# A twelve-layer decoder on one core: epsilon inside the aggregation of the norms' statistics, and new engine orders

## The chip, the cores and the metric

The kernel runs on one core of a Trainium2 chip. The metric is the device time of one launch in microseconds, the median of several runs. The engines are TensorE (PE), VectorE (DVE), ScalarE (ACT), GpSimd (POOL) and SyncE (SP, which only issues DMAs here).

## The reference, cut to what matters

`x` has 64 batches of 64 tokens of 128 features, and `ctx` is a second input of the same shape. Twelve layers are added to `x`, each on its normalised input:

```python
def _layernorm(x, axis=-1, eps=1e-05):
    m = jnp.mean(x, axis=axis, keepdims=True)
    v = jnp.var(x, axis=axis, keepdims=True)
    return (x - m) / jnp.sqrt(v + eps)
x = x + _L0_attn_ref(_layernorm(x, axis=-1), L0_attn_bv_q, L0_attn_bv_k, L0_attn_bv_v)
...
x = x + _L3_ffn_ref(_layernorm(x, axis=-1), L3_ffn_gate_w, ...)
```

Two of the layers, the kernel's `moe` (9 networks of 128 to 512 to 128) and `ffn` (6 such networks), are mixtures of experts that are computed for every token. The other ten are attentions and smaller feed-forward layers; some of them hold norms of their own (of the keys and of the queries in `mha`, of the attended values in `lin`, of the input again in `ttt`).

## The kernel before

The 4096 tokens are 16 **units** of 256 tokens (two tiles of 128 tokens), named a to p. A unit lives in one of four **slots** with its own SBUF buffers and two PSUM banks: a, e, i, m in slot 0, b, f, j, n in slot 1, and so on. All weights stay in SBUF. All data is float32.

Each engine has a fixed list of **stages** that every unit goes through (`STAGES`, line 32): 139 on PE, 82 on ACT, 119 on DVE, 21 on POOL. `ORDER` (from line 72) holds, for each engine, a string with one letter for each stage that is executed: the letter names the unit whose next stage the engine takes. So PE's string has 16 x 139 = 2224 letters, in lines of 112. An engine never takes a stage out of this order. If the next stage's input isn't ready, the engine waits on a semaphore, and all that is queued behind it waits too. Stages that depend on each other are linked by these semaphores (`u.done(stage)`), whatever engine they are on.

The stages of the experts on PE are `moe_h..`, `moe_y..`, `ffn_h..` and `ffn_y..` (lines 842 and 852): plain matmuls, eight 128-column products into a result and four 256-column ones into the hidden layer for each network. ACT applies SiLU (`moe`, line 928) or ReLU (`ffn`, line 1824), DVE adds the result to `x` (line 877). The activation functions of the other layers are Exp (lines 683, 740, 921, 1025, 1148, 1340, 1462, 1468, 1474), Tanh (522, 1020, 1021, 1220), Ln (1465) and Gelu (1620). ACT holds one table at a time: the compiler puts a table load ahead of an activation whose function the present table lacks.

A **norm** is a chain over four engines: DVE takes the statistics of `x` (`bn_stats`, line 405: for each tile and token, count, mean and summed squares of the even and of the odd elements, six values) and aggregates them to mean and variance (`bn_aggr`, line 409). POOL adds epsilon (line 417) and, once its own result is there, raises it to the power -1/2 (line 419). DVE subtracts and scales (line 434), PE transposes (line 446), ACT copies to SBUF (line 454). POOL does 15 such pairs for each unit, 240 in all (`rstd_pool`), besides four additions of biases and two other powers for each unit. On POOL they too stand in the order that its string sets.

Of the kernel before, what the change touches and what calls it, by code (L numbers as in the profile page):

```python
# [10 lines left out]
P = 128  # L11
# [66 lines left out]
abbcabcaabcaadadacabbabdebdbbdcbeedcdbbdbebcbcebcbcdbdecbecdcbdebcebecdcfccecefdcfceecdccefcefcecdcedcfdfcdccded  # L78
fdefefdecdefgfddefefgegededdeefdefgedefefegededfefgfdfgefdegdeggeeddfeffddgffgfefefgfgfedffefegfdfhfgfeffghfhfgf
efefhfgfhfgfghgfhefeegfhfefhfhgefgeghgfgfhgegghhfgeggfhgfgheghghgfgegfghgheghhfggggehfhgefghghfhgghefgehghghfghf  # L80
hhhgfhefhhghehgehhhfhgffgehfhhfhffgeffghhhhfghfhehehhfhgfgefhehgeeeeghfegfeehgeghefgegfehfffehgfgghfhgeghgeghhgg
ggehghegeeefghhfefefghghhhfhhhfghhfhhfhgggghggfheefefhefhefeefefgheggfhfhfefhhggehhgfefgfeffgfffehfehfghfhgfefgf
feeffhgefefgfehfhefhgefeghjeehegehgejghjggeehjeegejgeegeejegjghehejegjigjghhhgjgigijgjghgjhihhgihgjghgigjigjhgjh
# [36 lines left out]
liljljijljijkikiljlillkmkjmmkjmmllkkmjmkllmjmlmlkmjkljkmkkmjlkjmlkjllnmlknnmnlknlnkmnklmnmknnmlnklmmmlllknmnmmkl  # L120
nmlkomnoooonmloolomnooonnmnoomlonmonmnlmomnnnlmmomlmnoomolmnmomoommmnoloolmmnopmppmpmopmpponmpmppopppommmpommmpo
npmoopmonmppmpooomnmnoponpppopnnommnpomomnmnonopnomnomnnpmmonnpoomonpmnoonmnmpomnompomnnopoomopopopononopmpmpmmp
npoopmonpopompnpnpopopnmpmoonpmpmoponomppnmnnommppoopomonnpnmppmpmpopmnnpnppmooonmmmmnppoopnmpoopomonnopmpnmnppn
omnonpmonpmopmpnopnmnpmpoopnponppopnooonopnpnnoppnoppopnopnmopnponpopnoppnpononpppppnnnpnnpnpnppnnpnpnnpnnpponpn""",
    "pool": """
ababccdaabdbcdcdabcadaabbaababcabaccbbbcddaccbdcddacadcdbdbaaadcacbabbbdcbccdceecdddeefdfdfefggfgghhghhffefhefee
ffggfegfgeehefghhgggehhfhfghefhfefhgfgefeehehgggeghhhgjjhjjhiiiijkkkikllllkijliiijjjiikijkjkkjiliklkjkjlllilkikl
jijililikkjjijjkkkjllkmmklmllmlnnlmnnooonomommmppmppmmmopnoomnonnoonmomnopnpnoppmmpmpopmonpmpooonnopponnnpppnppn""",
    "sync": """
abaacbbdccddfeffgheegghhijiikjjlkkllmommpnooppnn""",  # L130
# [197 lines left out]
class Slot:  # L328


    def __init__(self, nc, ctx, s):
# [12 lines left out]
        self.stats = sb("stats", [P, 4, 6])  # L344
# [241 lines left out]
def ctx_dve(k, dve, u):  # L586
# [3 lines left out]
    for j in range(TILES):  # L590
        last = v.bn_stats(sl.stats[:, 2 + j, :], sl.b0[:, tok(j)])
# [1508 lines left out]
```

## Time and profile before

| | us |
|---|---|
| median of 3 runs (1948.82 to 1958.24) | 1953.05 |
| the profiled execution | 1958.55 |
| its span, first to last instruction | 1956.7 |
| PE busy | 1826.1 |
| DVE busy | 1342.6 |
| ACT busy | 1041.4 |
| POOL busy | 350.1 |

The profiled execution lasts 1.85 us longer than its span, and 0.3% longer than the median. Busy time is the union of the instructions' times on an engine. "PEclk" is the share of TensorE's full clock that was granted: 1.0 is 2.4 GHz, 0.5 is 1.2 GHz, and a value between is a mean over a stretch with both; over the whole span it is 0.964.

### The profile page before, as it was taken

The numbers are of one execution on the slowest core, as the hardware profiler recorded it, in microseconds if no ns is written. First come the engines' busy times: TensorE is split into PE (matmuls) and PEld (weight loads), VectorE is DVE, ScalarE is ACT, GpSimd is POOL, SyncE is SP. The second block draws the span as 40 slices with busy tenths as digits, with TensorE's granted clock in tenths as the row PEclk, the third lists the DMA queues.
The fourth block names the chain that finished last, engine by engine and source line by source line (L and its number), as shares of the span: only waits on it lengthen the run. The fifth ranks groups of instructions, "written<-read, shape, count | busy, mean of one in ns | idle before, by whom it ended". The sixth has DMA issues, their size and how long they took to land.

```text
span 1956.7 us, 41016 instructions
## 1 busy us (share of the span) xinstructions
PE 1826.1 (93%) x16342; PEld 1518.0 (78%) x16342; DVE 1342.6 (69%) x4491; ACT 1041.4 (53%) x2236; POOL 350.1 (18%) x646
## 2 busy tenths in 40 slices
PE   5999998899999998889999999888999999997999
PEld 4698866678888886658888878656888897775888
DVE  6725687867755668886775466897686566788764
ACT  2556663533366774554246676554335767855432
POOL 3101112321101111232200011222221011122220
PEclk8899997989999998899999999998999999998999
DMA  7000000000000000000000000000000000000000
GB/s 294 2 1 1 1 2 2 2 12 12 18 1 7 1 1 1 2 7 7 23 7 7 1 1 1 2 2 7 12 18 7 1 7 1 2 1 1 2 4 9
DMA packets 11280, 23.91 MB, mean 12 GB/s; under 512 B 1232, under 2 KB 9936, under 8 KB 10704
## 3 DMA queue, kind: packets, MB, share of 16 engines
q1 hardware_dynamic: 11088, 21.28, 3.0%
q8 instruction: 129, 2.11, 0.5%
q14 instruction: 63, 0.52, 0.1%
HBM read 19.18 MB, written 2.10 MB: 11 GB/s over the span
## 4 chain that ended last, share of the span: by engine, by line
PE 78%; DVE 15%; ACT 5%; issue 1%; POOL 1%; DMA 0%; SPq 0%; DVEq 0%
PE ps L852 21%; PE ps L842 19%; PE ps L642 2%; PE ps L446 2%; PE ps L1319 2%; PE ps L821 2%; PE ps L1327 2%; PE ps L657 1%; PE ps L649 1%; PE ps L1435 1%; PE ps L1605 1%; PE ps L1444 1%; PE ps L1590 1%; DVE t L1362 1%; PE ps L1598 1%
## 5 line engine op out<-in xcount | busy, mean ns | idle before, releaser
L928 ACT ACTIVATE e<-ps,w_moe 128x256 f32<-128x256 f32 x576 | 237.4, 475 | 150.5 <-PE ps L842 148.1
L852 PE MATMUL ps<-w_moe,e 128*128 128x128 f32 x2304 | 300.6, 276 | 2.4 <-ACT e L928 2.2
L852 PEld LDWEIGHTS ps<-w_moe,e 128*128 128x128 f32 x2304 | 282.0, 191 | 19.3 <-issue 7.5
L417 POOL TENSOR_SCALAR rstd<-mv 128x2 f32<-128x2 f32 x240 | 55.3, 230 | 1291.5 <-DVE mv L409 983.2
L842 PE MATMUL ps<-yT,w_moe 128*128 128x256 f32 x1088 | 274.3, 383 | 0.3 <-DVE x L877 0.3
L877 DVE SCALAR_TENSOR_TENSOR x<-ps,w,x 128x128 f32<-128x128 f32 x384 | 115.4, 344 | 159.9 <-PE ps L852 158.8
L842 PEld LDWEIGHTS ps<-yT,w_moe 128*128 128x128 f32 x1088 | 191.2, 190 | 27.4 <-issue 5.9
L852 PE MATMUL ps<-w_ffn,e 128*128 128x128 f32 x1536 | 202.3, 277 | 0.5 <-DVE e L1838 0.5
L852 PEld LDWEIGHTS ps<-w_ffn,e 128*128 128x128 f32 x1536 | 189.7, 192 | 9.7 <-issue 5.1
L842 PE MATMUL ps<-yT,w_ffn 128*128 128x256 f32 x704 | 179.8, 386 | 0.4 <-DVE x L877 0.4
L419 POOL TENSOR_TENSOR rstd<-rstd,powers 128x2 f32<-128x2 f32 x240 | 175.6, 732 | 20.0
L454 ACT COPY yT<-ps 128x256 f32<-128x256 f32 x176 | 64.9, 373 | 157.6 <-PE ps L446 157.1
L1824 ACT ACTIVATE e<-ps,w_ffn 128x256 f32<-128x256 f32 x192 | 79.8, 471 | 114.8 <-PE ps L842 109.9
L842 PEld LDWEIGHTS ps<-yT,w_ffn 128*128 128x128 f32 x704 | 125.5, 192 | 19.3 <-issue 5.7
L434 DVE TENSOR_SCALAR y<-x,mv,rstd 128x128 f32<-128x128 f32 x352 | 109.6, 354 | 30.4 <-POOL rstd L419 29.8
L1838 DVE TENSOR_SCALAR e<-ps,w_ffn 128x256 f32<-128x256 f32 x192 | 83.5, 477 | 35.2 <-PE ps L842 34.9
L446 PE MATMUL ps<-w_const,y 128*128 128x128 f32 x352 | 72.1, 293 | 20.2 <-DVE y L434 19.0
L405 DVE BATCH_NORM_STATS2 stats<-x 128x6 f32<-128x128 f32 x352 | 84.4, 282 | 3.0 <-DMA x<-x_dram 0.2
L928 ACT ACT_TABLE_LOAD x63 | 80.8, 1283 | 1.1
L446 PEld LDWEIGHTS ps<-w_const,y 128*128 128x128 f32 x352 | 44.7, 148 | 45.5 <-DVE y L434 30.2
L474 DVE TENSOR_TENSOR x<-x,ps 128x256 f32<-128x256 f32 x112 | 46.6, 416 | 45.4 <-PE ps L1607 9.2
L714 DVE TENSOR_REDUCE t<-ps 128x16 f32<-128x1024 f32 x32 | 39.1, 1222 | 28.4 <-PE ps L642 28.1
(360 smaller groups left out, 3617.5 us busy)
## 6 DMA issues: line engine op xcount, KB each, us to landing
w_moe<-w_moe_dram SPq DMA_DIRECT2D x1, 4711.0 KB, 17.4
w_ffn<-w_ffn_dram SPq DMA_DIRECT2D x1, 3152.0 KB, 27.3
ctxv<-ctxv_dram SPq DMA_DIRECT2D x16, 136.0 KB, 2.3
x<-x_dram SPq DMA_DIRECT2D x16, 128.0 KB, 2.3
ctxT<-ctxT_dram SPq DMA_DIRECT2D x16, 128.0 KB, 2.3
out_dram<-x SPq DMA_DIRECT2D x16, 128.0 KB, 1.7
w_lha<-w_lha_dram SPq DMA_DIRECT2D x1, 1088.0 KB, 19.4
w_const<-w_const_dram SPq DMA_DIRECT2D x1, 818.5 KB, 4.4
```

Source lines behind the costliest of these rows:

```text
L405: last = v.bn_stats(sl.stats[:, j, :], sl.x[:, j, :])
L417: now = k.pool_step(g.tensor_scalar(sl.rstd[:, at:at + count], sl.mv[:, at:at + count, 1], EPS, None, ALU.add))
L419: g.tensor_tensor(sl.rstd[:, at:at + count], sl.rstd[:, at:at + count], k.minus_half[:, 0:count], ALU.pow).then_inc(u.signals(stage), 1)
L434: last = v.tensor_scalar(sl.y[:, j, :], sl.x[:, j, :], sl.mv[:, j, 0:1], sl.rstd[:, j:j + 1], ALU.subtract, ALU.mult)
L446: last = k.nc.tensor.transpose(sl.b0[:, tok(j)], sl.y[:, j, :], k.ident)
L454: k.nc.scalar.copy(sl.yT[:, :], sl.b0[:, 0:SLOT_TOKENS]).then_inc(u.signals(f"{name}_yT"), 1)
L842: last = mm(sl.ps[:, (e + second) % 2, (f % 2) * 256:(f % 2 + 1) * 256], w[f"W1_{IN_TURN[name][e]}"][:, f * P:(f + 1) * P], sl.yT[:, :], s ...
L852: last = mm(out, sl.e[:, f * 256 + j * P:f * 256 + (j + 1) * P], w[f"W2_{IN_TURN[name][e]}"][:, f * P:(f + 1) * P], start=(f == 0), stop=( ...
L877: last = v.scalar_tensor_tensor(out=sl.x[:, j, :], in0=sl.ps[:, e % 2, tok(j)], scalar=weight(j), in1=sl.x[:, j, :], op0=ALU.mult, op1=ALU ...
L928: last = a.activation(sl.e[:, f * 256:(f + 1) * 256], sl.ps[:, (e + h) % 2, (f % 2) * 256:(f % 2 + 1) * 256], ACT.Silu, bias=bias_of(w["b1 ...
L1824: last = a.activation(sl.e[:, f * 256:(f + 1) * 256], sl.ps[:, e % 2, f * 256:(f + 1) * 256], ACT.Relu, bias=bias_of(w["b1"], IN_TURN["ffn ...
L1838: last = v.tensor_scalar(sl.e[:, f * 256:(f + 1) * 256], sl.ps[:, (e + 1) % 2, (f - 2) * 256:(f - 1) * 256], bias_of(w["b1"], IN_TURN["ffn ...
```

## The change

The statistics buffer of a tile grows from six to nine values. The last three are a third group for the aggregation, beside the even and the odd elements: count 0, mean 0, and a sum of squares of 128 times epsilon. They are written once, by POOL at the start. The aggregation then gives a variance that has epsilon in it, and POOL's line 417 with the wait behind it is dropped: the power reads the variance from `mv` itself. Everything else that is computed stays.

All five strings of `ORDER` are new: `pe`, `act`, `dve`, `pool` and `sync`. They have the same letters as before, each the same number of times, in another order. The lists of stages are the same. Cut to the first four lines of PE's string and all of SyncE's:

```diff
 ORDER = {
     "pe": """
-abababcdabaccbaadcababacdbabbadaabcdbcabbdcadccababdcdbdacbaaadadccdabbdbabacbaaaacacacdbabbaabababcbabababababa
-babababababababacabacacbabbdacabadbcbcbcacdcabcbccbacbcdcabcbcabccdcdcdaccabcdbaaddcbacdcbcacdbcacdcdcdcdadcdadc
-dcdcbcdbdadbdadcdcdabdbacabadbcadaadadbabdddadcadbdbdcdadcbdabcabdbcdcbabcbcabbbcbcadbdbaaacbdacabdbaddcccdcdcdc
-bcdccccddcbbcdbbcdbabaacadcddddadaaddddcdadccccdcabdbabbacdabdbabbaadcccbcdadbaaddcabdcababacadabcabaaacabbababa
+ababbacdababcabacbababacdbacadbaacbbabdcaabadcbccbaabaadcdcbaabcabababcdaaabaabaabcabaabcacacbabacacacaaccaadbab
+acdacacbababbabababaabcbcbababdcbbcababdabcbcabcabbacababccdbbdabcaccdbacbaccccbdcabdcabcdcaccadacbcbaaaabcdccdd
+cadbabaaccabcabcdabdbdacddcadbdccbddcacddaabacadcbbaabddbbbcddbddcbdabdaabdbcdaddcadabdacbadcbdbdadcaccbadcdacbd
+bacdcbadabcccbcbaaacaacadadacdabadabadababaabcadcbdababaacaabacacadadcbcdebcdcdbbeebbdedebbcbcecbebcddbebeecbccb
...
     "sync": """
-abaacbbdccddfeffgheegghhijiikjjlkkllmommpnooppnn""",
+aaabcbbccdddefeeffghgghhiiijkjjkklllmnopnnmmoopp""",
 }
```

The rest of the diff, whole:

```diff
@@ -341,7 +341,7 @@
         self.c = sb("c", [P, 1024])
         self.d = sb("d", [P, 1024])
         self.e = sb("e", [P, 1024])
-        self.stats = sb("stats", [P, 4, 6])
+        self.stats = sb("stats", [P, 4, 9])
         self.mv = sb("mv", [P, 4, 2])
         self.rstd = sb("rstd", [P, 16])
         self.t = sb("t", [P, 128])
@@ -402,7 +402,7 @@
     else:
         dve.wait_ge(k.x_loaded[u.s], 16 * (u.round + 1))
     for j in range(TILES):
-        last = v.bn_stats(sl.stats[:, j, :], sl.x[:, j, :])
+        last = v.bn_stats(sl.stats[:, j, 0:6], sl.x[:, j, :])
     now = k.dve_step(last)
     dve.wait_ge(k.dve_step.sem, now)
     for j in range(TILES):
@@ -414,9 +414,7 @@
     g, sl = k.nc.gpsimd, u.sl
     yield stage
     pool.wait_ge(*u.done(given))
-    now = k.pool_step(g.tensor_scalar(sl.rstd[:, at:at + count], sl.mv[:, at:at + count, 1], EPS, None, ALU.add))
-    pool.wait_ge(k.pool_step.sem, now)
-    g.tensor_tensor(sl.rstd[:, at:at + count], sl.rstd[:, at:at + count], k.minus_half[:, 0:count],
+    g.tensor_tensor(sl.rstd[:, at:at + count], sl.mv[:, at:at + count, 1], k.minus_half[:, 0:count],
                     ALU.pow).then_inc(u.signals(stage), 1)
 
 
@@ -588,7 +586,7 @@
     yield "mha_kstats"
     dve.wait_ge(*u.done("mha_ctx"))
     for j in range(TILES):
-        last = v.bn_stats(sl.stats[:, 2 + j, :], sl.b0[:, tok(j)])
+        last = v.bn_stats(sl.stats[:, 2 + j, 0:6], sl.b0[:, tok(j)])
     now = step(last)
     v.tensor_tensor(mha_values(sl)[:, 0:MHA_D].rearrange("p e b h -> p b h e"),
                     sl.b1.rearrange("p (b h e) -> p b h e", b=SLOT_BATCHES, e=MHA_D),
@@ -696,7 +694,7 @@
     yield "mha_inner_stats"
     dve.wait_ge(*u.done("mha_q"))
     for j in range(TILES):
-        last = v.bn_stats(sl.stats[:, j, :], sl.b0[:, tok(j)])
+        last = v.bn_stats(sl.stats[:, j, 0:6], sl.b0[:, tok(j)])
     now = step(last)
     dve.wait_ge(step.sem, now)
     for j in range(TILES):
@@ -1073,7 +1071,7 @@
     yield "lin_inner_stats"
     dve.wait_ge(*u.done("lin_attended"))
     for j in range(TILES):
-        last = v.bn_stats(sl.stats[:, j, :], sl.b0[:, tok(j)])
+        last = v.bn_stats(sl.stats[:, j, 0:6], sl.b0[:, tok(j)])
     now = step(last)
     dve.wait_ge(step.sem, now)
     for j in range(TILES):
@@ -1739,7 +1737,7 @@
     yield "ttt_inner_stats"
     dve.wait_ge(*u.done("ttt_y"))
     for j in range(TILES):
-        last = v.bn_stats(sl.stats[:, j, :], sl.y[:, j, :])
+        last = v.bn_stats(sl.stats[:, j, 0:6], sl.y[:, j, :])
     now = step(last)
     dve.wait_ge(step.sem, now)
     for j in range(TILES):
@@ -2012,6 +2010,8 @@
                 nc.gpsimd.memset(k.minus_half, -0.5)
                 nc.gpsimd.memset(k.half, 0.5)
                 for sl in k.slots:
+                    nc.gpsimd.memset(sl.stats[:, :, 6:8], 0.0)
+                    nc.gpsimd.memset(sl.stats[:, :, 8:9], P * EPS)
                     nc.gpsimd.memset(sl.g[:, :], 0.0)
                     nc.gpsimd.memset(sl.wT, 0.0)
                     nc.gpsimd.memset(sl.w[:, :, :], 1.0)
```

## Rows read from the trace of the kernel before

**Rows 1.** The page, parts 1 and 2 (tenths of 40 equal slices).

```profile
PE 1826.1 (93%) x16342; PEld 1518.0 (78%) x16342; DVE 1342.6 (69%) x4491; ACT 1041.4 (53%) x2236; POOL 350.1 (18%) x646
...
PE   5999998899999998889999999888999999997999
...
PEclk8899997989999998899999999998999999998999
```

**Rows 2.** Busy time by stretch, cut where slots enter or leave expert stages.

```profile
core 0: us, PE busy (x) PEld busy (x) DVE busy (x) ACT busy (x) POOL busy (x), PEclk, DMA share, GB/s
0.00:81.80 81.80, 58.84 (x495) 42.56 (x496) 58.59 (x166) 25.34 (x50) 21.97 (x72) 0.77 0.46 177
81.80:229.70 147.90, 145.19 (x1092) 129.48 (x1093) 65.28 (x256) 93.40 (x199) 12.43 (x25) 1.00 0.00 1
229.70:270.50 40.80, 39.70 (x374) 33.36 (x373) 33.83 (x102) 26.73 (x54) 9.14 (x17) 1.00 0.01 2
270.50:401.50 131.00, 109.48 (x1252) 77.65 (x1250) 109.43 (x342) 67.08 (x152) 31.66 (x50) 0.88 0.01 4
...
751.90:878.60 126.70, 104.04 (x1245) 73.22 (x1243) 109.90 (x338) 66.91 (x151) 32.85 (x51) 0.91 0.01 4
...
914.70:1189.20 274.50, 269.33 (x2156) 235.27 (x2157) 169.46 (x585) 145.65 (x304) 35.09 (x72) 1.00 0.02 7
...
1237.90:1361.20 123.30, 99.27 (x1212) 71.51 (x1210) 107.44 (x323) 62.35 (x138) 32.03 (x48) 0.92 0.01 4
1361.20:1394.50 33.30, 33.21 (x272) 27.63 (x270) 19.86 (x82) 11.37 (x33) 6.64 (x13) 0.89 0.03 10
...
1665.50:1736.00 70.50, 66.49 (x601) 54.94 (x600) 53.48 (x178) 50.93 (x110) 15.81 (x26) 1.00 0.00 1
1736.00:1810.10 74.10, 61.89 (x701) 46.00 (x699) 64.21 (x202) 38.90 (x88) 18.30 (x31) 0.93 0.01 2
...
1866.60:1956.70 90.10, 86.74 (x601) 78.60 (x600) 47.20 (x181) 24.22 (x68) 9.40 (x18) 1.00 0.02 7
```

**Rows 3.** Groups of instructions on GpSimd, over the whole span.

```profile
L419 POOL TENSOR_TENSOR rstd<-rstd,powers 128x2 f32<-128x2 f32 x240 | 175.6, 732 | 20.0
L417 POOL TENSOR_SCALAR rstd<-mv 128x2 f32<-128x2 f32 x240 | 55.3, 230 | 1291.5 <-DVE mv L409 983.2 <-DVE mv L598 148.6 <-DVE mv L1080 73.6
```

**Rows 4.** Group of the aggregations on VectorE, over the whole span.

```profile
L409 DVE BATCH_NORM_AGGREGATE mv<-stats 128x2 f32<-128x6 f32 x352 | 43.7, 165 | 6.1
```

**Rows 5.** VectorE in order of time, short operations of rising width.

```profile
702.59 0.17 DVE L1245 TENSOR_TENSOR c<-b 128x8 f32<-128x8 f32 x1
702.79 0.17 DVE L1245 TENSOR_TENSOR e<-c,b 128x16 f32<-128x16 f32 x1
703.00 0.19 DVE L1245 TENSOR_TENSOR c<-e,b 128x32 f32<-128x32 f32 x1
```

**Rows 6.** Who waited for whom, PE: engine line, microseconds, times, longest.

```profile
PE ps L446 <- DVE y L434: 19.0, 17, 3.5
...
PE ps L1422 <- DVE c L1529: 7.6, 5, 3.2
```

**Rows 7.** Who waited for whom, VectorE, same columns.

```profile
DVE y L434 <- POOL rstd L419: 29.8, 44, 1.1
```

**Rows 8.** Groups of table loads on ScalarE, over the whole span.

```profile
L928 ACT ACT_TABLE_LOAD x63 | 80.8, 1283 | 1.1
...
L740 ACT ACT_TABLE_LOAD x20 | 25.7, 1283 | 0.3
```

**Rows 9.** ScalarE in order of time, around one table load.

```profile
305.43 0.31 ACT L1463 ACTIVATE a<-ps,w_mls 128x64 f32<-128x64 f32 x1
305.75 1.28 ACT L1465 ACT_TABLE_LOAD   x1
307.04 0.26 ACT L1465 ACTIVATE a<-a 128x64 f32<-128x64 f32 x1
```

**Rows 10.** Table loads in the stretch 1665.5 to 1736, ScalarE, by line.

```profile
L928 ACT ACT_TABLE_LOAD x6 | 7.7, 1283 | 0.1
...
L1025 ACT ACT_TABLE_LOAD x1 | 1.3, 1283 | 0.0
...
L1340 ACT ACT_TABLE_LOAD x1 | 1.3, 1283 | 0.0
```

**Rows 11.** The start, in order of time: buffer settings, first constant use.

```profile
0.72 0.11 POOL L2012 MEMSET powers<- 128x16 f32 x1 [0.29 <-POOLq L2078]
...
5.21 1.92 POOL L2025 COPY a<-w_const 128x16 f32<-128x16 f32 x12 [2.67 <-DMA w_const<-w_const_dram]
...
5.91 0.33 DVE L2049 TENSOR_TENSOR t<-t,w_bin 128x1 f32<-128x1 f32 x2 [5.91 <-ACT a L2038]
```

More of the change, by code:

```diff
@@ L79 @@
[L79 to L83, printed above, removed]
@@ new lines @@
+fgfgfefdddgfefegddgfdgdfdegdgeggefefefdegdegddfgegeegefggdgfegfdfgdeggfgfgdefggdfggdgegfhefgghfhgfefggffhegegehe
+ffeehghggffhgfghhgggfgfhfhegfhgheffeeghgfhgehhfgfeeffgheghhhghfgfhehhheghgehhehhfhgeghhffhhfgehehghfehfhgfhgfhgg
+ehhfhghghghfhgehfhgghhgfhghfhgefghfhgeeeefhgeffheehefeeeehgffhgfghfheghefgeghghefefefeheheffeegfghgihgffggfigfig
+ffhfihfighhffifgighfhghijiihghhhiigihijjghihgigjgiijhhgigjijiggijigjhjggigigiihgjhighjihijijihihijigjijgiijigihi
+gjhijhjijghjhggihhjhjijijijihigjijihijijijijijijihjjhjihjigjjhghigigjgijjkihjjijhikjhkjijihjhjjhkjjikhjihjkhkhhh
@@ new lines @@
+ihkhikjkjhhikhikjhhkjkihjiihhkihkikkhhiiihhikijlkkkijikiljlkkikjklkjklkikkjiljklkkjkjlkikliklikijkikjkiklkjklkjk
+lklkikjkjljkkjjklklkjkljiijjiilkjkiljlliiklkilkljlkllilklklijklklijlkllkiljklkjlijjlljlkljkljilklklklkkillkkllkj
+klklkljlljikjlikjilkljijikikjillilikiiijkklkiklikikljililjiijilijilikikikikljiljkmkkllkjjmljlkmllkljkjllkjlkljll
+jjkjjlklmjklmkjkkjlljjmkkmkjlkjjkmklklmlklmkllkkjmkjmkjkjmmklkljlljmjklmjmlmnlkklmnkmkmkmknlmolmlmnmlnmoommlmmnn
+lmmlmnmonnmlmolmmlnmlonlonmnlolomomnllmllmnolnlmnmomlmnlnmnmnmlonolmmlmlmmnnnonmnolnonomnmnolnonmnmnomnonlonnmln
@@ new lines @@
+monomomolmlolnlmonponmononopnpnmnmoponnpnmnmpnpnonmnpmpoponomonompmmpmnppoonmmopnompmnopopnonomonpopnppoonpmoono
+popnpnpompnpppnopmopmnpppopnpnnpopnpomppopnopmmnommpppmnnmpnpnpopnpopnpopnpompmmnnpopmonmppomponnmnnpmpnopnpompm
+omppomoonmnpnpononmnnpoponmoppoppnopopnpnpmpppmomonmpmmpnopomonomopnpmmmoonmnmnpmnmpmpnpmpnpnopnmomonomnmnonopop
+pnnopmpnpmponpmomnmompnopnpnopnnpnonopnpnonoopopppoopopopopopopopopopopopopopopopopopoppopopopop""",
+    "act": """
+abbaababacbcabccadabdbdcaabdabcbaacdacaabababbababaadcbacacbaabccaaccacacbbadabbacabbcababadabcbcbcbaababcacdcba
@@ new lines @@
+cdbabcbcadccaacdaacdbaaacabacbdabdcdadcbcbdcadabdddcaaabcdbacbbadbcbdbdbbadadacabacdbcdbdbacdaabcbbaacdcdcccccba
+baaccdadddbababbbcacacbadcdbcddbcbecbeedebdcbecbccdebceedbdbdecdedcddcedbdccdebdeeeedebdcdeeecddfcfeeffdeedcfcee
+fceefdefdeddcdfefefeefcfdfdffefdceefedfdfffgffggfgfdeefgedfgdeffgdgfeffegfegddgffeggffegedegegegedeeggfgfeggfdef
+ggffggfeegfhehghfeghfegfhfffgefghefgghfhfgegffghgeheefhffehghghhhfhfgehgehehehehgfghfhffghfhghehgggefhhgggfhghgf
+hfhfggheghhefhgeffeegggfhhhhggeffhheghggggfiiifhihgfighghghhighhhiihjijhijgjigghhijihijgiiighjghijiiiijhjhiigjih
@@ new lines @@
+ijjhhjhjhjgijijjiijhiijjihijjhhhjijiigijjhjjkhikhijkjikjijhkhhikijkjikjhjihkkiiikihiiikkikikklklijlkjklkjkijklij
+kkljiiikkjlkkljkkjilkikjjljjkjkljijiikijliklkljklllllilklkijlkjkiljlkijijkllkljljklklkkkkklklkjljlikjjkijlilklkl
+ikikikjkljklijljiljkikkkllkljmljljkkllkmllkklljlmljlmkjklklmjklllmkklmljmklkmljlmllmmnmkmlnmmnlmlnlmmomlonmomnmo
+mlnlmnlomolnmnolmonlmnmnmnmlnnmnomnonnomlnmonmomnnoononomomolmnmnooonpnpmpmpnnmopnnmopmnopnmpnmomnmmpompmopoonpn
+mponpopnpopmonnpppnpopmoopnopmpnpmnnpnpnmnmpnpmnompopnonpopmnmpnopomnpmpmonnnpopnmmppomommnonponpoonnpoopopopnpp
@@ new lines @@
+nppppmnommopnnpomopopmonompnppnmnoppooononppmpppnomooppopnpponoopoppopopopopopop""",
+    "dve": """
+abababbaabababcabcababcabcdabcabcddcabcdcdaccdabdbacdcdaabdacdbabaabadcaabdbbcbbaabcacccaccbcacdcacbabaaabaaaabc
+aaabaadaaaabcdbabaacbabbacbabdbcaabdaddbcababaabbacdbaaabcacddcdbdbbcbcacadacbabcadcccaabcbcaabccdaabcbbacbabdaa
+ababcdabcbcaaadccaabbaabcdbabcacabbccbbdacacaaacdcbabacabccbbaadaaabbdbaddacdcddabcbcabdbaddacbbacbcbacbcabddabd
+dacdcedbdebecbdecbecebedbbcecbecedbebcbdbebcecdcdbebdccbccedcdcebcdddbedcddcbedcebcecbdedececdbeddebecdbdfddcffc
@@ new lines @@
+fccfcefdfdfecfdfddfecdfdfdcefcedcfdddfecdfdefffddcddeedfcffecfcfdeefecedgedfdgedgefggegddgdfgeeggegfeegdgeddddfg
+eedfegdfgeedffeegfdggedgffdfefgefgefgefdggedegfefefegfdffgfffdfeegeeffdgehffhhhfeehfhefhgefhfhehehfhgfhefefgehfe
+ggeeghfffhgegffgffeegegfhgfghhgehefgfgeeggehehhghfeffhhggfefghfgeeehgfgffefheegeggffhgffgfgefhfgeeehggggfhgfffhh
+fheggffghfhehgefghhgefhefhgffheggfhhhhfehggehhgheghfgegghefghegfggghihiifgigifighifgihgigifgihfhighifhghighhgjij
+hjgjiggjjgjhihjghggijijgijghhjhjgihiiighjiihggjhhijhihhgjhhihjjjhghjhhjijgjjhhhjhihhihjijiihijhghhiijihghighigih
@@ new lines @@
+ikijkikihkihjkkhihihkijkhkkikihjjkihkhjikihjjhijkijhijkihijihkijikhkikhijlikiklkkjllkjlljklijijlikljllijjlkjilii
+iijkjlikjjjklijlkijijijkijlijijklkiljkiljiikkklkillilkliiklikikjijkkjlkjkkjlkjkijkkjjilkikijljkkkjijljkkjkjkijkl
+kikiklkjjjljliliikikljkijlkllikjjklkilkjklijlkikjllilklkikljikjkiljkllijkilkkijklljkmkjlmjlkmklmkjmkjlkljljlkjlk
+lkljkljlmkmkkkjmlmlkmkljmkklkjllklmjlmklkllkmlkljjlmllkjlmllklljkmjlmmnlmknnlnnlklmklmmnlomnomlmnolonnlnolmonlon
+llmolnloomollllnoonmlollnlmnnnomlnnnolnmnlnmmomnooommmnmmomnoolmmommonmolmmllmpommppmnpppnpmmpopppmnmpmpnnmnopmn
@@ L125 @@
+nmnmnpmponmnmnmpmnopnnpnnponppnpponnpnpnnmoompomnnmmnooponpnnmoomonmopmonoonopmmnnmpnomopmmommnnoopnpmopnmnmpnno
+mppnopnpmpoopmpnonmpmpmmpnpmnpnoopnpmnompnopmnonmnnppnonmpopnopnomnpnpmpmnpopopoppmpmnmommoomnonoonppnpmppnonomn
+ponpompopnnmnonopnopmponpoomopppmpnoponpppooooppmnoppmppnopopnopnopnopoopnoppopoopooppppnopopopopopopopopopopmop""",
     "pool": """
-ababccdaabdbcdcdabcadaabbaababcabaccbbbcddaccbdcddacadcdbdbaaadcacbabbbdcbccdceecdddeefdfdfefggfgghhghhffefhefee
-ffggfegfgeehefghhgggehhfhfghefhfefhgfgefeehehgggeghhhgjjhjjhiiiijkkkikllllkijliiijjjiikijkjkkjiliklkjkjlllilkikl
@@ L128 @@
-jijililikkjjijjkkkjllkmmklmllmlnnlmnnooonomommmppmppmmmopnoomnonnoonmomnopnpnoppmmpmpopmonpmpooonnopponnnpppnppn""",
+ababccababddccadbdcaaaababaabdabcbcacbbcaabcbcaacaacabdbdcdbbbdeebdcdbceedcccdcedcfffdfdfdddegdeegdeggeefefgffef
+efhhfhfhegefgghgeeeffgegeggffffhghfhhhghgiihgggihigjjghijjhhjhhhihihikkikikijiijjklljiljljjjiiklkikiijkkikkkjjil
+lkjljjlkkjlljmlmkkklkklmmllmnnllloonlnloonmommmpmpmpmpnnnnpnmnomnoonommnoppopompmmnnppmpnonnmonppnooppooopppopop""",
     "sync": """
-abaacbbdccddfeffgheegghhijiikjjlkkllmommpnooppnn""",
+aaabcbbccdddefeeffghgghhiiijkjjkklllmnopnnmmoopp""",
```

42 lines of the change are left out of this document (2 added, 40 removed).

## The prediction

> **What bounds the kernel now.** I read the page's busy times first. PE is busy for 1826.1 of 1956.7 us, the next engine for 1342.6 [rows 1]. So PE sets the end wherever it is fed, and only two things can be won: PE's idle time (130.6 us) and the time in which its clock is granted at the lower of its levels (the mean share is 0.964). The page's strip shows that neither is spread evenly. PE falls to 7 or 8 tenths in a few slices, and the clock falls in the same slices [rows 1].
>
> What these slices are I read from PE's order. I put each letter's stage beside it and call a slot "in experts" while its last PE stage is one of an expert network. After the start (60 letters before the first expert stage) the old string has 438 letters with no slot in experts, in four blocks (letters 290 to 414, 845 to 967, 1405 to 1520, 1984 to 2057), 603 with exactly one, and 1123 with two or more. The semaphore signals in the trace give the time of each block, and the table of busy time by stretch is cut there [rows 2]. For each stretch I take as **lost** its length less PE's busy time, plus PE's busy time times (1 less the granted clock):
>
> The start, 0 to 81.8, loses 22.96 + 58.84 x 0.23 = 36.5 us. The four stretches with no slot in experts lose 34.7, 32.0, 32.0 and 16.5, together 115.2 us of 455.1, or **0.263 us for each of 438 letters**. Seven stretches with mostly one slot in experts (first, worst and last but one are shown) lose 17.4 us of 327.7, on 391 letters, **0.0445 each**. The other five, mostly with two or more (first, third and last are shown), lose 19.5 us on 1340 letters, **0.0146 each**. The sum is 188.6 us. The reason shows in the same rows: with no slot in experts DVE is busy for 109.4 of 131.0 us and PE's instructions are many and short; with two, DVE is busy for 65.3 of 147.9 [rows 2]. Four units in short-stage layers at once starve PE. Expert matmuls, which need little of DVE, are the filler.
>
> **Part 1, the order.** I count the new string in the same way: 53 letters at the start, then 161 with no slot in experts (75 of them in one block near the end, letters 1987 to 2062, where the last units run out of company as before), 1013 with one and 997 with two or more. So the change takes three quarters of the starved blocks in the middle apart and lays them beside one unit's experts. At the old rates: 36.5 for the start, kept; 161 x 0.263 = 42.3; 1013 x 0.0445 = 45.1; 997 x 0.0146 = 14.6. That is 138.5 us lost in place of 188.6: **-50.1 us**. The weak factor is 0.0445, for it must now carry 1013 letters. The stretches behind it range from 1.1 us in 40.8 (the first) to 3.7 in 33.3 (the worst) [rows 2].
>
> **Part 2, what mixing costs on ACT.** The new ACT string puts SiLU more often between Exp, Ln and Gelu. Walking the old string with a table that holds SiLU and Tanh, one with Exp and Tanh, one with Gelu and Tanh and one with Ln gives 192 loads, exactly what the groups of the trace add up to (63 ahead of line 928 and so on) [rows 8]. The new string gives 237: **45 more loads**, 1.283 us each, 57.7 us more of ACT's time. ACT has room (1041.4 us busy), so they cost only where PE waits for the delayed result. Bounds: nothing, and 57.7 us. Nearest row: the one-slot stretch 1665.5 to 1736 holds 13 loads [rows 10] and loses 4.0 us for every reason together [rows 2], at most 0.31 each. I take 0.3: 45 x 0.3 = **+13.5 us**.
>
> The row around a load shows the activation ahead ending at 305.74, the load from 305.75 to 307.03 and the next activation at 307.04 [rows 9]. "ScalarE: Activation LUTs" of the Trainium skill (What ACT_TABLE_LOAD costs) has about 1283 ns for the load and a drain of about 1380 ns with it, 2.66 us for a switch, and advises to group work by table set; no idle time of a drain's length is in this row. By that page of the Trainium skill 45 switches would take 120 us of ACT's time in place of 57.7.
>
> **Part 3, the norms.** POOL's addition takes 230 ns and the wait behind it 20.0 us / 240 = 83 ns; the power is kept at 732 [rows 3]. So each of 240 chains is 0.31 us shorter, 75 us off POOL, which is idle for four fifths of the span. On the path this counts where PE waits for line 434: 17 waits, 19.0 us [rows 6], 17 x 0.31 = 5.3 us. The widest bound is DVE's: 44 waits for the power ahead of line 434 [rows 7], 44 x 0.31 = 13.6 us, if every one reached PE. Fewer waits will be left when the starved blocks go, so I take **-4 us**. The lower end is 0.
>
> The aggregation reads nine values, not six; it takes 165 ns [rows 4]. No row has nine. Short DVE operations hardly grow with width: 8 elements 0.17 us, 16 also 0.17, 32 0.19 [rows 5]. Three more would be a few ns, 352 x 3 ns = 1 us on an engine that isn't the bound: nothing. The far end, a second pass over the data, doubles it: 352 x 165 ns = 58 us of DVE time, and 0.33 us in each chain, which would eat the 0.31. The nearest rows speak against it.
>
> Edits that I cost at nothing: eight more buffer settings at the start, about 0.1 us each, ahead of what DVE waits for. POOL's settings begin at 0.72 us, while the first constants land at 5.2 and DVE first starts at 5.9 [rows 11]; three us of cover are left. The power now waits for DVE itself, where the addition did, so nothing new queues on POOL. SyncE's string moves each slot's reload of `x` closer behind its store; should it wait there, the next unit's context load queues behind it, but the DMA share in the middle is 0.01 to 0.03 [rows 2], and these loads are wanted only when a slot turns over. They would cost if a slot started its next unit late.
>
> **Sum.** -50.1 + 13.5 - 4 = -40.6 us. On the profiled execution's 1958.55 that is 1918.0; this execution is 0.3% above the median 1953.05 of the runs, so the forecast for the median is **1912.5 us**, 2.1% faster. Its own range is 1895 to 1935. The end is PE still; late next is DVE in what is left of the starved blocks.
>
> **Rivals.**
>
> *Mixing is free.* One unit's experts fill all holes and the loads are hidden: -50.1 - 5.3, and 1953.05 - 55.4 = 1898, down to 1875 if the one-slot stretches also lose less than before. For it: the first one-slot stretch loses 1.1 us in 40.8 [rows 2]. Against it: 45 more loads.
>
> *The waits only move.* A static order hides a chain only by the letters that stand inside it. Between `mls_gates` and `mls_arg_psum`, where PE waited 7.6 us at line 1422 [rows 6], the median is 8 letters in both strings; ahead of the transposes of `lin` it falls from 7 to 5. If the short hops stall PE beside an expert unit as they did without one, the order gives nothing: about 1950 us, no change.
>
> *Every load is on the path.* 57.7 us against 54.1: 1957 us, no change either. A full 1.283 us each is four times what the nearest stretch allows. By the 2.66 us of the Trainium skill's page "ScalarE: Activation LUTs" (What ACT_TABLE_LOAD costs), all of it on the path, the time would be 2019.
>
> *One expert unit isn't enough filler* (the slower side). With three units in short-stage layers beside one in experts, that one also waits: its own matmuls follow one another through ACT and DVE, whose queues are full of the other three. If the 1013 one-slot letters lose half of the starved rate, 0.13 each, they lose 132 us and not 45: +87, and the kernel takes 1912.5 + 87 = 1999 us. It turns slower from (45.1 + 40.6) / 1013 = 0.085 a letter on. The worst of the seven stretches had 3.7 us on 38 letters, 0.097 [rows 2], so this isn't remote.
>
> *The change doesn't do what it says:* the two-pass aggregation above gives back the 4 us at most, inside every case's range.
>
> **How the numbers follow.** Forecast 0.42, mixing free 0.20, waits only move 0.14, loads on the path 0.08, not enough filler 0.16. The predicted time is the first one's, 1912.5. The range runs from 1875, the low end of the free case, to 1962, past both cases of no change and the first part of the slower one; what is left out is most of the last case and a little below, under 0.2. A measurement of this kernel can tell about 0.5%, 10 us, from no change. Faster by more: 0.42 + 0.20 and a little of the moved waits, 0.64. Within: 0.19. Slower: 0.17.
>
> **What the profile after would show.** PE's strip without the 7s and 8s in its middle, and the clock near 1.0 there; one low block near the end that stays. ACT's table loads 237. Line 417 gone, 240 powers at about 730 ns; the aggregation at 165 to 175 ns. PE's idle time near 90 us and lost time near 150. Wrong would be: lost time of 0.085 us or more for each one-slot letter, an aggregation near 330 ns, or PE waiting for ACT at lines 852 and 842 by tens of us, behind table loads.

## The result and the profile after

| | before | after |
|---|---|---|
| median | 1955.35 us (4 runs) | 1910.13 us (4 runs, 1909.45 to 1911.80) |
| ratio to before | 1 | 0.9766 (95% interval 0.9749 to 0.9783) |
| profiled execution, span | 1956.7 us | 1910.0 us |
| mean granted clock | 0.964 | 0.977 |

The kernel is 2.3% faster; 1912.5 us had been forecast. All ratios compare fast executions alone: left out as slow are one of 3006.61 us (mean granted clock 0.551) of the first experiment and one of 1977.98 us of the old order with Tanh, whose trace is read for counts only. With two lines fewer ahead of them, most lines have moved up by 2: the norm's subtraction is line 432 (434 before), its power 417 (419), the transposes 444 (446), SiLU 926 (928). The page after, its lines of busy time, of PE's tenths and of the clock, answers to [rows 1]:

```profile
PE 1807.6 (95%) x16342; PEld 1506.6 (79%) x16342; DVE 1341.4 (70%) x4491; ACT 1100.6 (58%) x2281; POOL 294.3 (15%) x414
...
PE   6899989989999998999999999999999999988999
...
PEclk7799999989999999999899999999999999999999
```

Of the four low blocks of PE's strip the three in the middle are gone. The clock's row keeps two single 8s in its middle; they are the stretches from 381.5 and from 907.8, which have no slot in experts. PE itself is 18.5 us shorter busy for the same 16342 instructions, since less of its work falls at the lower clock: busy time times 1 less the mean clock falls from 65.7 to 41.6 us. PE's idle time falls from 130.6 to 102.4 us.

The busy time by stretch, as in [rows 2], cut where the number of slots in expert stages changes in the new order (the `logits` and `wT` stages of an expert layer count as expert stages). The stretches from 381.5, 720.6, 907.8 and 1695.3 have none, those from 229.4, 1115.1 and 1197.6 have one, the last mostly two or more:

```profile
core 0: us, PE busy (x) PEld busy (x) DVE busy (x) ACT busy (x) POOL busy (x), PEclk, DMA share, GB/s
0.00:76.40 76.40, 55.84 (x431) 41.26 (x432) 53.94 (x155) 23.04 (x47) 16.91 (x62) 0.71 0.48 189
229.40:332.30 102.90, 93.66 (x963) 74.38 (x963) 79.27 (x250) 77.93 (x149) 17.24 (x22) 1.00 0.01 4
381.50:402.90 21.40, 16.80 (x142) 12.73 (x142) 17.27 (x65) 6.61 (x25) 10.29 (x10) 0.76 0.07 22
720.60:751.60 31.00, 26.61 (x241) 18.85 (x240) 24.76 (x81) 15.43 (x32) 3.62 (x6) 0.89 0.01 1
907.80:933.90 26.10, 23.89 (x320) 18.05 (x318) 20.03 (x52) 10.63 (x17) 4.23 (x5) 0.80 0.05 17
1115.10:1191.60 76.50, 71.89 (x748) 59.39 (x747) 58.74 (x184) 58.89 (x110) 14.53 (x16) 1.00 0.01 3
1197.60:1272.70 75.10, 72.38 (x624) 58.86 (x625) 52.39 (x180) 52.16 (x107) 12.75 (x16) 0.98 0.02 5
1695.30:1768.70 73.40, 61.02 (x539) 44.52 (x540) 66.25 (x216) 40.92 (x91) 16.98 (x22) 0.95 0.00 1
1768.70:1907.10 138.40, 137.76 (x1243) 120.33 (x1241) 87.03 (x324) 52.26 (x132) 18.96 (x23) 1.00 0.01 3
```

Lost time (length less PE busy, plus PE busy times 1 less the clock) no longer comes in blocks of more than 30 us: the stretches at 381.5, 720.6 and 907.8 lose 8.6, 7.3 and 7.0 us. The one at 1695.3, the last units without company, loses 15.4 us, as the old one did there (16.5). The one-slot stretches at 229.4 and 1115.1 lose 9.2 and 4.6. Cut at every change of the number of slots, on both sides:

| | before: letters, lost us, each | after: letters, lost us, each |
|---|---|---|
| start | 60, 36.5 | 53, 36.8 |
| no slot in experts | 438, 115.2, 0.263 | 161, 39.1, 0.243 |
| one | 603, 24.0, 0.040 | 1013, 44.9, 0.044 |
| two or more | 1123, 13.1, 0.012 | 997, 17.3, 0.017 |
| sum | 188.7 | 138.1 |

The lost time fell by 50.6 us, the span by 46.7. The prediction had 138.5 lost for the order by itself, and with its loads and norms 148 for the whole change; it used 0.0445 for a one-slot letter. It had PE's idle time near 90 us, where it is 102.4.

GpSimd's and VectorE's groups, where [rows 3] and [rows 4] had 732, 230 and 165 ns:

```profile
L417 POOL TENSOR_TENSOR rstd<-mv,powers 128x2 f32<-128x2 f32 x240 | 172.4, 721 | 1300.3 <-DVE mv L409 962.7 <-DVE mv L1078 150.4 <-DVE mv L596 104.0
```

```profile
L409 DVE BATCH_NORM_AGGREGATE mv<-stats 128x2 f32<-128x9 f32 x352 | 46.6, 174 | 6.1
```

The addition is gone, the power takes what it took, and three values more cost an aggregation 9 ns. Two of the table loads' groups (the count over all of them is 237) answer to [rows 8], and then the waits of PE and of VectorE to [rows 6] and [rows 7]:

```profile
L926 ACT ACT_TABLE_LOAD x90 | 115.5, 1283 | 1.6
...
L738 ACT ACT_TABLE_LOAD x21 | 26.9, 1283 | 0.4
```

```profile
PE ps L444 <- DVE y L432: 10.9, 19, 1.7
...
PE ps L850 <- ACT e L926: 8.4, 12, 1.4
...
PE ps L1420 <- DVE c L1527: 3.0, 3, 2.2
```

```profile
DVE y L432 <- POOL rstd L417: 21.4, 34, 0.8
```

PE waits for the norms' result for 10.9 us and not 19.0. Grown is the wait for SiLU's result at line 850, 8.4 us where it was 2.2 (line 852 before):

```profile
PE ps L852 <- ACT e L928: 2.2, 3, 0.8
```

### The profile page after: what moved, and what is told of

Its sections match the earlier page's. It is cut to its first block, busy times and chain, and to the rows that moved or that the text cites. A ratio compares the mean times of both kernels' runs of the same rounds, so it can differ in the third digit from the quotient of the medians.

```text
span 1910.0 us, 40829 instructions
## 1 busy us (share of the span) xinstructions
PE 1807.6 (95%) x16342; PEld 1506.6 (79%) x16342; DVE 1341.4 (70%) x4491; ACT 1100.6 (58%) x2281; POOL 294.3 (15%) x414
## 4 chain that ended last, share of the span: by engine, by line
PE 80%; DVE 9%; ACT 8%; issue 1%; DMA 0%; POOL 0%; SPq 0%; DVEq 0%; ACTq 0%
PE ps L850 22%; PE ps L840 18%; PE ps L444 2%; PE ps L640 2%; PE ps L1317 2%; PE ps L1442 2%; PE ps L655 2%; PE ps L1325 2%; PE ps L1596 2%; PE ps L647 1%; PE ps L1603 1%; ACT e L926 1%; PE ps L819 1%; PE ps L1433 1%; PE ps L1271 1%
## 5 line engine op out<-in xcount | busy, mean ns | idle before, releaser
L417 POOL TENSOR_TENSOR rstd<-mv,powers 128x2 f32<-128x2 f32 x240 | 172.4, 721 | 1300.3 <-DVE mv L409 962.7
L850 PE MATMUL ps<-w_moe,e 128*128 128x128 f32 x2304 | 309.7, 278 | 8.8 <-ACT e L926 8.4
L840 PE MATMUL ps<-yT,w_moe 128*128 128x256 f32 x1088 | 279.8, 385 | 2.1 <-DVE x L875 1.3
L1822 ACT ACTIVATE e<-ps,w_ffn 128x256 f32<-128x256 f32 x192 | 80.3, 471 | 83.8 <-PE ps L840 82.6
L432 DVE TENSOR_SCALAR y<-x,mv,rstd 128x128 f32<-128x128 f32 x352 | 107.6, 351 | 22.5 <-POOL rstd L417 21.4
L926 ACT ACT_TABLE_LOAD x90 | 115.5, 1283 | 1.6
L444 PE MATMUL ps<-w_const,y 128*128 128x128 f32 x352 | 70.5, 288 | 12.0 <-DVE y L432 10.9
L712 DVE TENSOR_REDUCE t<-ps 128x16 f32<-128x1024 f32 x32 | 39.1, 1221 | 27.0 <-PE ps L640 26.9
L409 DVE BATCH_NORM_AGGREGATE mv<-stats 128x2 f32<-128x9 f32 x352 | 46.6, 174 | 6.1
## 6 DMA issues: line engine op xcount, KB each, us to landing
w_moe<-w_moe_dram SPq DMA_DIRECT2D x1, 4711.0 KB, 17.3
```

The costliest lines, as they stand in the source:

```text
L417: g.tensor_tensor(sl.rstd[:, at:at + count], sl.mv[:, at:at + count, 1], k.minus_half[:, 0:count], ALU.pow).then_inc(u.signals(stage), 1)
L432: last = v.tensor_scalar(sl.y[:, j, :], sl.x[:, j, :], sl.mv[:, j, 0:1], sl.rstd[:, j:j + 1], ALU.subtract, ALU.mult)
L444: last = k.nc.tensor.transpose(sl.b0[:, tok(j)], sl.y[:, j, :], k.ident)
L840: last = mm(sl.ps[:, (e + second) % 2, (f % 2) * 256:(f % 2 + 1) * 256], w[f"W1_{IN_TURN[name][e]}"][:, f * P:(f + 1) * P], sl.yT[:, :], s ...
L850: last = mm(out, sl.e[:, f * 256 + j * P:f * 256 + (j + 1) * P], w[f"W2_{IN_TURN[name][e]}"][:, f * P:(f + 1) * P], start=(f == 0), stop=( ...
L926: last = a.activation(sl.e[:, f * 256:(f + 1) * 256], sl.ps[:, (e + h) % 2, (f % 2) * 256:(f % 2 + 1) * 256], ACT.Silu, bias=bias_of(w["b1 ...
```

## The experiments

Each run is compared with runs of the kernel before on the same chip; "ratio" is to those.

**The norm alone, and the order alone.** First epsilon in the aggregation with the old strings:

```diff
-    now = k.pool_step(g.tensor_scalar(sl.rstd[:, at:at + count], sl.mv[:, at:at + count, 1], EPS, None, ALU.add))
-    pool.wait_ge(k.pool_step.sem, now)
-    g.tensor_tensor(sl.rstd[:, at:at + count], sl.rstd[:, at:at + count], k.minus_half[:, 0:count],
+    g.tensor_tensor(sl.rstd[:, at:at + count], sl.mv[:, at:at + count, 1], k.minus_half[:, 0:count],
```

> The norm part alone: epsilon in the aggregation, POOL only forms the power, all five strings of the order as before. By the prediction's sum the norms are worth -4 us (0 to -5.3 on PE's path, -13.6 if every wait of VectorE reached PE): about 1951 us where before is 1955. Rival 'the norms are most of the gain': near 1910. Rival 'the two-pass aggregation eats it': 1955 or more; the trace of after has 174 ns for an aggregation, which already speaks against it.

Measured: ratio 1.0022 (1.0012 to 1.0032), 1957.64 us against 1952.44. Then the new strings with the old norm, the same diff the other way round in the kernel after:

> The order part alone: the five new strings, with the old norm (POOL adds epsilon, waits, forms the power). If order and norm add up as the prediction has it, this kernel takes 4 us more than after: about 1914. Rival 'the new order was made for the short chain': its letters ahead of the transposes are fewer, so all of the 0.31 us in each of 240 chains can reach PE, up to 74 us; a tenth to a third of that would be 1917 to 1935.

Measured: ratio 0.9848 (0.9825 to 0.9870), 1925.54 us. Its executions spread from 1918.55 to 1927.96 us. So the order alone, with the table loads that it brings, gives 1.5%, 30 us (25 to 34), and the norm edit gives 0.82% of 1955 us, 16 us, once the order is there (the two intervals together allow 11 to 21), but nothing (by the interval a loss of 2 to 6 us) without it. Who waited for whom, VectorE for the power and PE for the subtraction, old strings with the short chain:

```profile
DVE y L432 <- POOL rstd L417: 15.6, 28, 0.8
```

```profile
PE ps L444 <- DVE y L432: 17.6, 16, 3.2
```

and new strings with the long one:

```profile
DVE y L434 <- POOL rstd L419: 43.5, 62, 1.5
```

```profile
PE ps L446 <- DVE y L434: 18.4, 27, 1.9
```

In the old order VectorE's wait falls from 29.8 to 15.6 us, and PE's from 19.0 only to 17.6: the time that VectorE is spared isn't on the path. In the new order the old chain makes VectorE wait for 43.5 us in 62 places and PE for 18.4; with the short chain these are 21.4 and 10.9. The difference of PE's waits, 7.5 us, is half of the 16. All of PE's idle time in the one-slot stretches falls from 49.4 to 43.4 us, and what they lose by the clock from 5.0 to 1.4.

**A shorter chain still.** The power is replaced by a product of constants in the new and in the old order:

```diff
-    g.tensor_tensor(sl.rstd[:, at:at + count], sl.mv[:, at:at + count, 1], k.minus_half[:, 0:count],
-                    ALU.pow).then_inc(u.signals(stage), 1)
+    g.tensor_tensor(sl.rstd[:, at:at + count], k.small[:, 0:count], k.small[:, 0:count],
+                    ALU.mult).then_inc(u.signals(stage), 1)
```

> The kernel after with the power in the norms replaced by a product of two constants (what is computed changes: every norm is scaled by 0.09). The chain of a norm is shorter by about another 0.5 us (a small POOL operation takes about 0.22 us, the power 0.72). Theory 'in the new order PE stands behind the norms': the first 0.31 us were worth 15 us there (1925.5 against 1910), so the next 0.5 us is worth 5 to 15 us: 1895 to 1905. Rival 'the new order was fitted to the short chain and what is left waits on other things': within 3 us of 1910.

> The same in the old order: epsilon in the aggregation and the power replaced by a product of constants (every norm is scaled by 0.09), 0.8 us shorter a chain than before. The first 0.31 us gave nothing there (1957.6 against 1952.4). Theory 'the old order has room ahead of the transposes': again nothing, 1948 to 1958. Rival 'the norms bound the starved stretches': 0.5 us in some 60 chains of these stretches and more, 1925 to 1940.

The operation is 0.51 us shorter, as its group on GpSimd in the new order shows:

```profile
L417 POOL TENSOR_TENSOR rstd<-powers 128x2 f32<-128x2 f32 x240 | 50.7, 212 | 1391.0 <-DVE mv L409 1033.5 <-DVE mv L1078 157.1 <-DVE mv L596 109.7
```

Measured: new order 0.9781 (0.9760 to 0.9802), 1912.44 us, no faster than after. Old order 1.0005 (0.9985 to 1.0025). VectorE's wait for the power's result in the new order is 6.7 us in 22 places here, after 43.5 and 21.4, but PE's wait for the subtraction is still 9.0 us, after 18.4 and 10.9. So the addition costs the new order 16 us, but with the power alone a chain shorter still wins nothing in it, and in the old order no shortening wins anything.

**Table loads.** At line 926 (928) Tanh is computed in place of SiLU. Beside Exp it brings no load of its own: the traces show 67 loads in all and 69, for 192 and 237.

```diff
-ACT.Silu,
+ACT.Tanh,
```

> The kernel before with Tanh in place of SiLU in the moe networks. This changes what is computed, on purpose: Tanh is in every table that the other activations use, so by the count over ACT's string the table loads fall from 192 to 67, 125 fewer, at the same duration of an activation. At 0.3 us on the path for each load (the prediction's price): 37 us faster than before, about 1918. Rival 'loads are hidden': within 5 us of before. Rival 'every load is on the path': 1.283 x 125 = 160 us faster.

> The kernel after with the same replacement of SiLU by Tanh (what is computed changes as in the run before this one). By the count the table loads fall from 237 to 69, 168 fewer. At 0.3 us each: 50 us faster than after, about 1860, and 54 to 58 us faster than the old order with Tanh, since both now have the same loads: the gain of the order without the price of mixing. Rival 'loads are hidden': within 5 us of after, and 45 us faster than the old order with Tanh. Rival 'every load is on the path': 215 us faster.

Measured: old order 0.9976 (0.9961 to 0.9992), new order 0.9724 (0.9698 to 0.9749). In the old order 125 loads fewer give 0.24%, 5 us (2 to 8). In the new one 168 fewer give 0.9766 - 0.9724, 0.42%, 8 us (2 to 14). (The 12.7 us quoted in a later expectation is the difference of two medians from different chips; the ratios are the better measure.) That is 0.04 and 0.05 us for a load, and by the intervals below 0.1 in both. The gain of all the change is 2.34% with SiLU and 2.52% with Tanh: what mixing costs through table loads is their difference, 3.5 us, with intervals that reach from below 0 to about 10.

Why so little: ACT in order of time, in the kernel after. A load doesn't wait for the data of its activation: each of the 236 loads behind another instruction begins within 0.03 us of that one's end. Here it runs from 507.06 to 508.34, while VectorE still works on `d`, and the activation begins at 509.34:

```profile
507.06 1.28 ACT L681 ACT_TABLE_LOAD   x1
509.34 1.06 ACT L681 ACTIVATE d<-d 128x1024 f32<-128x1024 f32 x1 [1.00 <-DVE d L714]
```

Where ACT is behind, load and activation stand in line, and a load delays the result in full:

```profile
319.18 1.28 ACT L1338 ACT_TABLE_LOAD   x1
320.47 0.63 ACT L1338 ACTIVATE c<-c 128x512 f32<-128x512 f32 x1
321.12 1.28 ACT L926 ACT_TABLE_LOAD   x1
322.41 0.84 ACT L926 ACTIVATE e<-ps,w_moe 128x256 f32<-128x256 f32 x2
323.27 1.28 ACT L1338 ACT_TABLE_LOAD   x1
```

Of the 213 loads of the kernel after that stand first in a stage, 16 are over before the stage's input is there, 55 are under way when it comes, and 142 begin when it's there already. Even these only matter where PE has nothing else queued. Then one that puts loads into the worst place, between the networks of one unit:

```diff
-ACT.Silu,
+ACT.Gelu if e == 4 else ACT.Silu,
```

> The kernel after with Gelu in place of SiLU in the fifth network of moe (what is computed changes). Gelu lies in another table: by the count 253 loads in place of 237, and the loads stand between networks of the same unit. At the price that the Tanh runs give for a load in the new order (12.7 us for 168, 0.08 each): +1 us, 1911. At the prediction's 0.3: +5 us, 1915. Rival 'every load is on the path': +20 us, 1930.

Measured: ratio 0.9835 (0.9797 to 0.9870), 1923.75 us. That is 0.69%, 13.5 us for 16 loads more, 0.84 us each (0.4 to 1.3 by the intervals), several times the average price. All 16 stand at line 926, most of them ahead of the fifth and the sixth network. PE's wait for SiLU grew:

```profile
PE ps L850 <- ACT e L926: 11.0, 16, 1.4
```

from 12 waits to 16. This is 2.6 us, and all of PE's idle time grows by 4.7; most of the rest is the granted clock, 0.971 in the profiled execution where after had 0.977. A likely reading is that a unit's own networks follow one another through ACT, so that a load there is on the path, and next to other units' Exp it mostly isn't; it isn't shown load by load. All three theories that were written down for this run missed (1911, 1915, 1930).

**VectorE's load.** The multiplication of the queries in `lha` is left out, 32 times 0.70 us, in the old and in the new order:

```diff
-        now = step(v.reciprocal(inverse, total))
-        dve.wait_ge(step.sem, now)
-        v.tensor_tensor(half_of, half_of, spread(inverse, 2, 64), ALU.mult).then_inc(u.signals(f"lha_qn{j}"), 1)
+        v.reciprocal(inverse, total).then_inc(u.signals(f"lha_qn{j}"), 1)
```

> The kernel before without the multiplication by the inverse sums in the lha layer (line 1375, 32 times 0.70 us on VectorE, 22 of them in the four starved stretches; the queries stay unnormalised, so the output differs). Theory 'VectorE's load starves PE where no slot is in experts' (it is busy for 84% there): most of 22 x 0.70 = 15 us comes back, 1938 to 1944. Rival 'there the latency of the chains counts, not VectorE's load': only the chains of this layer get shorter, 0 to 5 us.

> The same removal in the kernel after. Theory 'the new order hides VectorE's work behind expert matmuls': less comes back than in the old order, 0 to 6 us, 1904 to 1910. Rival 'every us of VectorE beside one slot in experts is on the path': 15 to 22 us, below 1896.

Measured: old order 0.9890 (0.9869 to 0.9911), 21.5 us faster, where 13 to 19 had been expected. New order 0.9778 (0.9747 to 0.9810), nothing against after's 0.9766 (the intervals leave 7 us either way). This is the clearest of the pairs: 32 x 0.70 = 22.4 us of VectorE's work is worth about all of itself in the old order and little or nothing in the new. The old order's first starved stretch is 121 us long now, not 131, and the clock is 0.94 in it, not 0.88:

```profile
270.00:391.20 121.20, 102.42 (x1252) 73.14 (x1250) 104.76 (x335) 67.06 (x152) 31.72 (x50) 0.94 0.01 4
```

By the same cut as in the table, the four starved stretches together are 18.4 us shorter of the 24.9 of the whole span. Over the whole kernel PE's idle time falls only from 130.6 to 125.2 us. Most of the rest is the clock, 0.976 and not 0.964 on average, so the near match of 21.5 with 22.4 is partly luck.

The pair doesn't separate two causes. The multiplication loads VectorE, and it also stands in the `lha` layer's own chain, at whose end PE waits (line 1296 for line 1375). Before, and in the old order without it, where PE waits there for line 1373:

```profile
PE ps L1296 <- DVE c L1375: 7.9, 5, 2.8
```

```profile
PE ps L1296 <- DVE t L1373: 2.1, 3, 0.9
```

So 5.8 us of the gain can be this chain itself, whatever VectorE's load. In the new order PE waits for this multiplication for 0.4 us, which fits both readings too. Work taken from VectorE where no PE stage waits for it would tell; it wasn't run.

**What stands close.** The last question was whether the mix of slots is the whole story. All five strings of the kernel after were changed by moving single letters (on PE by 2 to 3 places in the median, by 56 at most), with PE's mix nearly kept (141 and 145 letters with no slot in experts, 161 in after); the norm is after's. By the prediction's rates the mix of the second would lose 136 us, after's 138.5. The first of PE's lines of 112 letters, in the kernel after and in the second of these kernels:

```diff
-ababbacdababcabacbababacdbacadbaacbbabdcaabadcbccbaabaadcdcbaabcabababcdaaabaabaabcabaabcacacbabacacacaaccaadbab
+ababacbdababcacbabaababcbacadbadbabbcacabdacbabcbdcaaaababbcdabaacacdaaaacabbaaacabbdabacaabcdbaaacaabdaababbaca
```

> The kernel after with five other strings, got from its own by moving single letters a few places (same stages, same letters, epsilon in the aggregation). The large pattern stays: 141 letters with no slot in experts (161 in after), 1033 with one, 998 with two or more, 214 table loads by the count (237). Theory 'the mix of slots alone sets what PE loses': by the rates of before 36.5 + 37.1 + 46.0 + 14.6 = 134 us lost where after's count gave 138.5, so about 1905. Rival 'at a given mix the loss sits in single hops whose letters stand too close': with the letters moved apart 30 to 80 us come back, 1830 to 1880.

> As the searched strings before, with four times as many letter moves tried: 204 table loads by the count, 145 letters with no slot in experts, 1061 with one, 965 with two or more. Theory 'single hops are the loss at a given mix, and most of it is taken by now': 0 to 8 us below the first searched kernel, 1838 to 1846. Rival 'strings fitted this closely to one timing lose on the chip what they win on paper': 1850 or more.

Measured: 0.9437 (0.9404 to 0.9471), 1845.94 us, and 0.9409 (0.9396 to 0.9422), **1841.12 us**: 5.9% faster than before and 3.6% faster than after. The page of the second:

```profile
PE 1782.6 (97%) x16342; PEld 1501.2 (82%) x16342; DVE 1340.6 (73%) x4491; ACT 1052.9 (57%) x2248; POOL 295.9 (16%) x414
...
PE   5999999989999999999999999999999999999999
...
PEclk8799999999999999999999999999999999989999
```

and two of its one-slot stretches, which hold nearly the same letters as those of the kernel after from 229.4 and 1115.1 (236 to 350 and 1283 to 1370, where after has 236 to 352 and 1281 to 1374), by the same columns as above:

```profile
221.20:315.60 94.40, 92.26 (x931) 73.66 (x929) 79.70 (x251) 72.77 (x142) 16.43 (x21) 1.00 0.01 2
1066.70:1136.40 69.70, 68.42 (x741) 56.70 (x740) 55.45 (x171) 52.00 (x101) 12.19 (x15) 1.00 0.01 4
```

In the first PE is busy for 92.3 of 94.4 us; in after it was 93.7 of 102.9. ACT has 33 instructions fewer, all of them table loads, which by the Tanh pair's 0.05 us each is about 2 us of the gain. By the same cut as in the table, 145 letters with no slot in experts lose 0.193 each (27.9 us), 1061 with one lose 0.011 (11.8 us), 965 with two or more 0.008 (7.3 us), and the start 35.6: 82.6 us in all. A one-slot letter loses a quarter of what it lost in after. At nearly the same mix the loss differs by 55 us, so the mix doesn't set the loss by itself; the place of the single letters counts for more than all of the change from before to after.

The same strings with the old norm:

> The same searched strings with the norm of before (POOL adds epsilon, waits, forms the power): the strings were fitted to the chain that is 0.31 us shorter. In after's strings the short chain was worth 15 us, in before's nothing. Theory 'strings that were searched with the short chain need it, since their letters stand as close as it allows': 10 to 25 us slower than with epsilon in the aggregation. Rival 'the norm edit is worth what it saves on POOL alone': within 3 us.

Measured: 0.9490 (0.9477 to 0.9503), 0.81% or 16 us slower than with the short chain, as in after's order. VectorE's wait for the power shows the fit:

```profile
DVE y L434 <- POOL rstd L419: 56.6, 83, 1.5
```

## Why the prediction was right or wrong

**What bounds the kernel** held. PE's idle and low-clock time in stretches without experts was what the change won (115.2 us fell to 39.1). That VectorE's load starves PE there was read from the busy shares. The pair without the `lha` multiplication fits it, but the same run also shortens a chain that PE waited for, so it is supported and not fully shown.

**Part 1, the order, -50.1 us.** The run of the order alone holds the 45 table loads too, so it is to be compared with parts 1 and 2 together: -36.6 forecast, -30 measured. In lost time the two came out as forecast: by the cut of the table this run loses 150.9 us, where 138.5 + 13.5 = 152.0 had been expected. But the span fell by 33.0 us for 37.8 us of lost time; span less lost time rose by 5 us, which the sum had at nothing. With the loads at what they cost (below), the order without them is worth 33.5 us, and the step is 17 us too high. The rate of 0.0445 for a one-slot letter was hit by the kernel after, 0.044, but partly by luck: the measured rate has the loads' price and the short chain in it, which the prediction counted apart. With the old norm the same letters lose 0.054. That the rate isn't a property of the mix is shown by the searched strings (0.011).

**Part 2, table loads, +13.5 us.** The count was exact (192, 237, and 67 and 69 in the Tanh kernels). The price was mis-sized: 0.3 us each was the most that a stretch allowed. The loads cost 0.04 to 0.05 on average, which is 2 us for the 45, or 3.5 us by the difference of the two gains; 3.5 is used here. The rival with every load on the path falls by this. The 16 loads between a unit's own networks cost 0.84 each, which no average showed. In the trace an activation follows its load by 0.01 us (320.47 behind 319.18 plus 1.28). The Trainium skill ("ScalarE: Activation LUTs", What ACT_TABLE_LOAD costs) has 1283 ns for the load, with which every row agrees, and 2.66 us for a switch with the drain beside it; there the measurement differs, and it decides.

**Part 3, the norms, -4 us.** This step failed. It priced the shorter chain in the old order's waits, where it's worth nothing (1.0022), and assumed that it would be worth less in the new one. In the new order the edit is worth 16 us: with the long chain VectorE would have waited in 62 places for the power and not in 44. The letter counts that the prediction gave to a rival ("ahead of the transposes of `lin` it falls from 7 to 5") point that way, but weakly: over the transposes of all layers the mean is 7.3 letters in the old string and 6.8 in the new, the median 6 in both. On VectorE's own string the subtraction follows its statistics with no letter between in 14 places of the old order and in 22 of the new. Which of these places cost the 16 us wasn't traced. The aggregation's price, 9 ns each, was within what was said. The unmeasured edits, SyncE's string among them, weren't tried apart.

**The sum** of -40.6 us against 45 measured hides three misses: the order without its loads 17 us too high, the loads 10 too dear, the norms 12 too low. Taken with signs, -50.1 + 13.5 - 4 stands against -33.5 + 3.5 - 16 = -46, so that the total came out near is in part luck. *Not enough filler* fell: a one-slot letter lost 0.044, not 0.085. *The waits only move* fell as a whole, but its argument was right in part: 16 of the 46 us came only with the shorter chain.

## What to carry to other kernels

In a kernel whose engines run fixed interleaved lists, find first which neighbours starve the bounding engine, and lay long work of one unit beside short work of another; here that gave 30 us, and moving single letters after that 69 more. What a shorter chain is worth depends on the order: nothing in the old one, 16 us in the new one and in the searched one, so the two have to be measured together and apart. Price a step in the schedule that it will run in, not in the one that it comes from.

## What had not been expected of the hardware

A table load is carried out ahead of the wait for its activation's input (507.06 to 508.34, activation at 509.34), so it delays nothing where ACT would be idle for 1.28 us anyway; no drain of its own shows beside it: in the kernel after the next activation begins within 0.03 us of the load's end in 220 of 236 cases. A power of 2 elements for each lane takes 721 ns on GpSimd and a product 212. Strings that differ by small moves of single letters kept their gain from one execution to the next: the two searched kernels ran at 1838 to 1850 us in all their runs, 60 to 72 us below after's median.
